# Unrolled programs with constant waits, and destination-logit rows fetched for 128 tiles by one indirect transfer

## What was changed

The four looping programs are written out straight: every wait is on a constant, and register-counted waits, the steps that settle them, and the copies of a pass's slice (`endS`, `relS`) go. Three-fold buffers are indexed by `k % 3`, a number of waits that others imply are left out, and some DVE steps of layer 1 stand in another order. POOL's 3224 gathers stay.

In layer 2 the 1612 SP loads of 512 bytes go. Instead SP writes a table `ldw` of 6273 rows, whose row n is the 128 logits from node n on, with one transfer from DRAM to DRAM (3.2 MB). POOL fetches 128 rows of it at once, one for each tile, by 13 indirect transfers among its gathers; the first stands behind the 13th gather of the layer and waits for the whole table. PE transposes the 128 rows, and ACT keeps the result in `ldT`, from which each half takes its 26 columns.

```diff
+K0 = PASSES * GROUPS
+HALVES = 2 * PASSES
+LISTS = -(-TILES // 128)
...
+    ldw = nc.dram_tensor("ldw", (NP - 127, 128), fp32, kind="Internal").ap()
...
-            a_pass(0)
-            with eng.Fori(1, PASSES) as i:
-                a_pass(i)
-            a_pass(PASSES, max(k for k, _ in stages))
+        def groups(stages):
+
+            for step in range(K0 + max(k for k, _ in stages)):
+                for k, f in stages:
+                    if 0 <= step - k < K0:
+                        f(step - k, (step - k) % GROUPS)
...
+        def lists_at(q):
+
+            return [c for c in range(LISTS) if max(-1, c * 128 // SC - 3) == q]
...
-            def load_group(i, s):
-                q = i * 2 + s
-                after(sp, lw_tr, q - 1)
-                settle(sp, "sp")
-                for c in range(2):
-                    at = bases(mybir.EngineType.SP, q * SC + c * HC, HC)
-                    for j in range(HC):
-                        sp.dma_start(LW[c * HC + j:c * HC + j + 1, s, :], ld_d[0:1, ds(at[j], 128)]).then_inc(lw_in[s], 16)
+            sp.dma_start(ldw[:, :], bass.AP(ld_d.tensor, 0, [[1, NP - 127], [1, 128]])).then_inc(ldw_in, 16)
+
+            def load_group(q, s):
                 after(sp, sq2_a, 2 * (q - 1))
-                settle(sp, "sp")
                 sp.dma_start(near[:, s, :], meta[0:1, ds(q * (SC * T), SC * T)].broadcast_to([128, SC * T])).then_inc(near_in[s], 16)
...
-            for q in range(PASSES * 2):
+            def window_list(c):
+
+                after(pool, lw_tr, c - 1)
+                pool.indirect_dma_start(LW[:, c % 2, :], None, ldw[:, :], bass.IndirectOffsetOnAxis(ap=bcol[:, c:c + 1], axis=0)).then_inc(lw_in[c % 2], 16)
+
+            for q in range(HALVES):
+                for c in lists_at(q):
+                    window_list(c)
                 for j in range(SC):
+                    if q == 0 and j == HC:
+                        pool.wait_ge(bcol_in, 32)
+                        pool.wait_ge(ldw_in, 16)
+                        for c in lists_at(-1):
+                            window_list(c)
                     if j % HC == 0:
                         after(pool, t_mm, (q - 2) * SC + j + HC)
-                        after(pool, z_mm, q - 1)
                     gather(G[:, q % 2 * SC + j, :], x1_tab[:, :], q * SC + j).then_inc(rows_landed[q % 2], 16)
...
+            def keep_windows(c):
+
+                n = min(128, TILES - c * 128)
+                act.wait_ge(lw_tr, c + 1)
+                nc.scalar.copy(ldT[:, c * 128:c * 128 + n], bank[7][:, 128:128 + n]).then_inc(ldt_ok, 1)
...
+            def tr_windows(c):
+                pe.wait_ge(lw_in[c % 2], c // 2 * 16 + 16)
+                after(pe, ldt_ok, c)
+                nc.tensor.transpose(bank[7][:, 128:256], LW[:, c % 2, :], ident[:, :]).then_inc(lw_tr, 1)
...
-            groups(dve, [(6, add_up(0)), (2, scan), (6, add_up(1)), (4, ends), (6, add_up(2)), (6, add_up(3))])
+            groups([(6, add_up(0)), (2, scan), (6, add_up(1)), (4, ends(0)), (6, add_up(2)), (4, ends(1)), (6, add_up(3)), (4, ends(2, 3))])
```

More of the change, by code:

```diff
@@ L153, in build @@
         inv = z([N])[0:1, :]
+        bcol = sb("bcol", [128, LISTS], i32)
+        ldT = endT
         dens = sb("dens", [128, N // RP])
@@ L161, in build @@
         sel = sb("sel", [128, SC])
-        endS = sb("endS", [128, 2, PASS])
-        relS = sb("relS", [128, 2, SC])
         carry = sb("carry", [128, 1])
@@ L183, in build @@
             "sc1_ok", "nm_ok", "lp_ok", "ls_ok", "cp_ok", "n1_t2", "x1t_ok", "ld_mm", "ldb_ok", "tab_out"))
-        cleared, ends_in, rel_in = sem("cleared"), sem("ends_in"), sem("rel_in")
-        lw_hi, lw_mid, z3_ok = sem("lw_hi"), sem("lw_mid"), sem("z3_ok")
+        cleared = sem("cleared")
+        lw_hi, lw_mid, z3_ok, ldt_ok, bcol_in, ldw_in = (sem(n) for n in ("lw_hi", "lw_mid", "z3_ok", "ldt_ok", "bcol_in", "ldw_in"))
         meta_in = [sem(f"meta_in{i}") for i in range(2)]
@@ L266, in by_block @@
             return a.rearrange("f (b q) -> f q b", b=SB)
[L268 to L273, removed]
         def stage(eng, unit, parity):
@@ L282, in stage, with lists_by @@
             return f
+        def lists_at(q):
+            return [c for c in range(LISTS) if max(-1, c * 128 // SC - 3) == q]
+        def lists_by(q):
+            return sum(len(lists_at(u)) for u in range(-1, q + 1))
         def part(s, k):
@@ L328, in _, with windows @@
             sp.wait_ge(list_tr, 3 * COLS)
-            def windows(i, g):
-                at = bases(mybir.EngineType.SP, i * PASS + g * GT, GT)
-                after(sp, x_mm, (i - 1) * GROUPS + g + 1)
-                settle(sp, "sp")
+            def windows(k, g):
+                at = bases(mybir.EngineType.SP, k * GT, GT)
+                after(sp, x_mm, k - GROUPS + 1)
                 for j in range(GT):
@@ L340, in spread @@
                 after(sp, scan_ok, (i - 1) * GROUPS + b)
-                after(sp, dist_ok, (i - 1) * GROUPS + b)
-                settle(sp, "sp")
                 for k in range(2):
@@ L345, in spread @@
                                  meta[k:k + 1, ds(i * (PASS * T) + a * CH, (b - a) * CH)].broadcast_to([128, (b - a) * CH])).then_inc(bc_in[half], 16)
[L347 to L357, removed]
+            for k in range(K0):
+                i, g = divmod(k, GROUPS)
+                if g in (0, 7):
+                    spread(i, g // 7)
+                windows(k, g)
             def store_tab(h, p, w):
@@ L375, in _ @@
             sp.wait_ge(ld_put[1], 16 * ODD)
-            def load_group(i, s):
-                q = i * 2 + s
-                after(sp, lw_tr, q - 1)
-                settle(sp, "sp")
-                for c in range(2):
-                    at = bases(mybir.EngineType.SP, q * SC + c * HC, HC)
-                    for j in range(HC):
-                        sp.dma_start(LW[c * HC + j:c * HC + j + 1, s, :], ld_d[0:1, ds(at[j], 128)]).then_inc(lw_in[s], 16)
+            sp.dma_start(ldw[:, :], bass.AP(ld_d.tensor, 0, [[1, NP - 127], [1, 128]])).then_inc(ldw_in, 16)
+            def load_group(q, s):
                 after(sp, sq2_a, 2 * (q - 1))
-                settle(sp, "sp")
                 sp.dma_start(near[:, s, :], meta[0:1, ds(q * (SC * T), SC * T)].broadcast_to([128, SC * T])).then_inc(near_in[s], 16)
                 after(sp, dif_ok, q - 1)
-                settle(sp, "sp")
                 sp.dma_start(mts[s][0:SC], meta[1:4, ds(q * (SC * T), SC * T)].rearrange("k (t e) -> t k e", e=T)).then_inc(meta_in[s], 16)
[L392 to L396, removed]
+            for q in range(HALVES):
+                load_group(q, q % 2)
             sp.wait_ge(sum_ok, TILES)
@@ L432, in _ @@
             nc.gpsimd.iota(iota_2[:, :, :], pattern=[[1, 128], [0, 2]], base=0, channel_multiplier=0, allow_small_or_imprecise_dtypes=True).then_inc(consts, 1)
+            nc.gpsimd.memset(bcol[:, :], 0).then_inc(pads, 1)
             nc.gpsimd.iota(neg_p, pattern=[[0, 1]], base=0, channel_multiplier=-1, allow_small_or_imprecise_dtypes=True).then_inc(consts, 1)
@@ L497, in _ @@
             pool.wait_ge(tab_out, 16 * STEPS)
-            for q in range(PASSES * 2):
-                for j in range(SC):
+            def window_list(c):
+                after(pool, lw_tr, c - 1)
+                pool.indirect_dma_start(LW[:, c % 2, :], None, ldw[:, :], bass.IndirectOffsetOnAxis(ap=bcol[:, c:c + 1], axis=0)).then_inc(lw_in[c % 2], 16)
+            for q in range(HALVES):
+                for c in lists_at(q):
+                    window_list(c)
+                for j in range(SC):
+                    if q == 0 and j == HC:
[3 more added lines that the diff above has]
+                            window_list(c)
                     if j % HC == 0:
                         after(pool, t_mm, (q - 2) * SC + j + HC)
-                        after(pool, z_mm, q - 1)
                     gather(G[:, q % 2 * SC + j, :], x1_tab[:, :], q * SC + j).then_inc(rows_landed[q % 2], 16)
@@ L521, in _ @@
                 act.dma_start(BE, be.rearrange("(n a) -> n a", a=1).broadcast_to([128, 1])).then_inc(weights_in, 16)
+            act.wait_ge(pads, 6)
+            with nc.allow_non_contiguous_dma(reason="one number for each tile"):
+                whole = (LISTS - 1) * 128
+                act.dma_start(bcol[:, 0:LISTS - 1], dst[0:whole * T].rearrange("(c p e) -> p c e", p=128, e=T)[:, :, 0]).then_inc(bcol_in, 16)
+                act.dma_start(bcol[0:TILES - whole, LISTS - 1:LISTS], bass.AP(dst.tensor, whole * T, [[T, TILES - whole], [1, 1]])).then_inc(bcol_in, 16)
             act.wait_ge(weights_in, 16 * 18)
@@ L546, in _, with distance, one_hot, relu @@
             keep_list(endT, 2)
[L549 to L555, removed]
+            def distance(k, g):
+                if g in (0, 7):
+                    act.wait_ge(bc_in[g // 7], k // GROUPS * 32 + 32)
```

(253 more changed lines are left out.)

## The program it belongs to

```python
# layer 1: edge network, maximum over the edges of each destination
h = x @ W1 + b1
e = concatenate([h[dst], h[src] - h[dst]])
m = relu(relu(e @ W2 + b2) @ W3 + b3)
x = layernorm(x + relu(segment_max(m, dst)))
# layer 2: attention, softmax over the edges of each destination
ld, ls = x @ we_dst, x @ we_src
logit = leaky_relu(ld[dst] + ls[src] + be)
ev = exp(logit - segment_max(logit, dst)[dst])
a = ev / segment_sum(ev, dst)[dst]
c = segment_sum((x @ w_proj + b_proj)[src] * a, dst)
h = relu(relu(concatenate([elu(c), x]) @ w1 + b1) @ w2 + b2)
x = layernorm(x + gamma * (h - mean(h, 0)) / sqrt(var(h, 0) + eps) + beta)
```

## Baseline

| what | value |
|---|---|
| time, median of 3 (lowest to highest) | 4382.87 us (4380.21 to 4383.76) |
| the profiled execution: its time, its span | 4384.04 us, 4382.3 us |
| busy PE / PEld / DVE / ACT / POOL | 71 / 57 / 57 / 36 / 71% |
| chain that ended last: POOL / PE / issue / DVE / DMA | 42 / 22 / 18 / 6 / 6% |
| granted TensorE clock, mean | 0.765 |
| DMA | 115 GB/s mean |

### One profiled run, no edit

The page is one execution under the profiler, slowest core; times in us unless marked ns, Lnnn a source line. Parts: engine busy times, 40 slices in busy tenths (PEclk is TensorE's granted clock), DMA queues, the critical chain, the costliest instruction groups (busy, mean ns, idle before and its releaser), DMA issues.

```text
span 4382.3 us, 92081 instructions
## 1 busy us (share of the span) xinstructions
PE 3113.3 (71%) x18203; PEld 2519.1 (57%) x18203; DVE 2490.7 (57%) x8082; ACT 1579.9 (36%) x2332; POOL 3113.1 (71%) x3276
## 2 busy tenths in 40 slices
PE   4699888888888888888645665655656656666556
PEld 3577777777777777777434444544544445444442
DVE  3466665656665665665745555555555555555556
ACT  2455444444444444544432222222222222222214
POOL 3777777777777777777477777777777777777740
PEclk9899999999999999999866655555566655555657
DMA  5655555555555555545133333333333333333310
GB/s 123 188 171 157 168 154 149 168 153 152 169 149 160 164 146 166 161 144 171 39 101 82 79 87 79 79 87 79 79 87 79 87 79 79 86 80 79 87 33 30
DMA packets 409473, 505.06 MB, mean 115 GB/s; under 512 B 101159, under 2 KB 330081, under 8 KB 409118
## 3 DMA queue, kind: packets, MB, share of 16 engines
q1 hardware_dynamic: 301598, 284.83, 20.8%
q0 software_dynamic: 104832, 216.49, 20.5%
q10 hardware_dynamic: 2690, 0.73, 0.1%
HBM read 486.41 MB, written 15.26 MB: 114 GB/s over the span
## 4 chain that ended last, share of the span: by engine, by line
POOL 42%; PE 22%; issue 18%; DVE 6%; DMA 6%; DVEq 3%; SPq 1%; ACT 1%; ACTq 0%; POOLq 0%
POOL G L472 42%; PE bank L753 3%; PE bank L864 3%; PE bank L754 3%; PE bank L775 3%; PE bank L760 3%; DMA G<-q_tab,srcT 2%; DMA G<-x_tab,srcT 2%; PE bank L766 2%; DVEq L248 1%; DVE Z L1129 1%; DVE accT L1008 1%; DVEq L203 1%; DVE Z L998 1%; PE bank L834 1%
## 5 line engine op out<-in xcount | busy, mean ns | idle before, releaser
L472 POOL DMA_INDIRECT G<-q_tab,srcT x1612 | 1532.1, 950 | 510.5 <-issue 481.3
L472 POOL DMA_INDIRECT G<-x_tab,srcT x1612 | 1526.1, 947 | 495.7 <-issue 478.1
L864 PE MATMUL bank<-Z,G 128*128 128x128 f32 x3224 | 905.3, 436 | 302.8 <-DVE Z L1129 284.2
L864 PEld LDWEIGHTS bank<-Z,G 128*128 128x128 f32 x3224 | 726.7, 295 | 445.9 <-issue 346.7
L1008 DVE TENSOR_TENSOR accT<-accT,bank 128x128 f32 x1612 | 450.1, 279 | 736.6 <-PE bank L775 597.0
L1129 DVE TENSOR_SCALAR Z<-iota,relS,evr 128x128 f32<-128x128 f32 x1612 | 578.8, 365 | 426.1 <-issue 264.8
L753 PE MATMUL bank<-ident,G 128*128 128x128 f32 x3224 | 650.0, 284 | 146.3 <-DMA G<-q_tab,srcT 98.6
L754 PE MATMUL bank<-Z 128*128 128x128 f32 x3224 | 641.5, 282 | 0.0
L753 PEld LDWEIGHTS bank<-ident,G 128*128 128x128 f32 x3224 | 509.1, 199 | 158.2 <-issue 157.6
L1137 DVE SCALAR_TENSOR_TENSOR Z<-Z,evr,bank 128x128 f32 x1612 | 554.1, 344 | 40.6 <-DVE Z L1137 24.9
L986 DVE TENSOR_TENSOR_SCAN Z<-Z,bank 128x512 f32<-128x512 bf16 x403 | 515.4, 1279 | 71.2 <-PE bank L760 54.3
(11 more groups left out here) (163 smaller groups left out, 2215.1 us busy)
## 6 DMA issues: line engine op xcount, KB each, us to landing
Z<-p_tab SPq DMA_DIRECT2D x1612, 64.0 KB
Z<-meta SPq DMA_DIRECT2D x62, 896.0 KB
Z<-meta SPq DMA_DIRECT2D x62, 832.0 KB
Z<-meta SPq DMA_DIRECT2D x62, 768.0 KB
G<-q_tab,srcT POOLq DMA_INDIRECT x1612
G<-x_tab,srcT POOLq DMA_INDIRECT x1612
Z<-ld_d SPq DMA_DIRECT2D x1612, 0.5 KB
x_tab<-X SPq DMA_DIRECT2D x13, 264.0 KB, 2.1
```

What stands on the lines that cost most here:

```text
L472: return pool.indirect_dma_start(to, None, of, bass.IndirectOffsetOnAxis(ap=srcT[:, t:t + 1], axis=0))
L864: nc.tensor.matmul(bank[u][:, 0:128], G[:, s * SC + j, 1:F + 1], EW[u], start=True, stop=True).then_inc(t_mm, 1)
```

## On the chip

The edit cost 3.7% of the run time.

The changed kernel took 4544.69 us (median of 8 runs, 4541.03 to 4547.12) against 4382.71 us before (median of 8, 4380.21 to 4383.83): 162.0 us slower, ratio 1.0369 with a 95% interval of 1.0358 to 1.0381. Its profiled execution took 4545.79 us, with a span of 4544.0 us.

The account below looks back on a forecast made before the run. The prediction took POOL (GpSimd) with its 3224 gathers to bound both layers. It summed 4383 + 16 for list transfers + 14 of waiting for the table - 2 at the drains = 4411 us, range 4394 to 4432 us.

Parts of the forecast that it names:

- GpSimd's gathers bound the kernel: Both layers: 3224 gathers on POOL, one per 1.254 us, take 4064 of the 4382 us.
- work taken from the other engines gives back little: Loops, register waits, slice copies and 1612 small loads off PE, ACT, DVE and SP: perhaps 2 us back where layers drain.
- the 13 list transfers add 16 us: Layer 2, POOL: thirteen more indirect transfers at 1.25 us each make 16 us.
- GpSimd would stand 7 to 25 us for the table: Start of layer 2: POOL waits for the table copy, landing between 2232 and 2250 us; 14 us in the likeliest case.
- 48 ns a packet: SP's queue: time of one packet on its engine, giving some 19 us for the copy of 6273 rows on 16 engines.
- 22 to 40 us: Start of layer 2: estimated time of the table copy beside running gathers.
- no second stall follows: Layer 2, after the table: consumers start later, but POOL's ring is filled later as well, so no second stall.
- the time could end no slower: Whole kernel: early copy and shorter drain, 4383 + 16 - 22 gives 4377 us; chances faster 0.07, within 0.2% 0.07.
- an early copy: Start of layer 2: the table copy lands before POOL needs it, so POOL does not wait.
- a drain of layer 1 cut by 22.5 us: End of layer 1: straight programs cut the whole 22.5 us that POOL waited for the layer to drain.
- the 2 us of the sum: Where the layers drain: perhaps 2 us given back by the work taken away, subtracted in the forecast.

## Looking back

### Why the prediction was wrong

**The main cause.** The kernel became 162 us slower because GpSimd, which bounds both layers, stood still once for 143.3 us, until a 3.3 MB table of shifted copies had been written. The copy ran on one DMA engine: its 6529 rows of 512 bytes went at 23.5 ns a row with a DMA share of 0.07, about 1/16, and its semaphore got a single update at the end. 6529 is a prime. With 6256 = 16 x 391 rows and nothing else changed, the semaphore got 16 updates, read as one from each of 16 engines, the wait was 2.6 us and the time 4398.4 us.

**That GpSimd's gathers bound the kernel, and that work taken from the other engines gives back little: right.** A gather and the issue before it took 1.25 us before and after. With the straight programs alone, and the small loads put back, the kernel took 4385.5 us against 4381.2 us: nothing gained, and no loss clear of the interval (ratio 0.9999 to 1.0018).

**That the 13 list transfers add 16 us: right.** Each was 0.94 us busy, and all but the first came after 0.30 us of issue. With the copy spread, 4381.2 us before + 16.3 us for the lists + 2.6 us of wait makes 4400 us, and 4398.4 us was measured. So the change costs time even without the long wait.

**That GpSimd would stand 7 to 25 us for the table: wrong, and this step alone missed the range.** The prediction took 48 ns a packet from SyncE's queue, whose transfers as a whole are mostly windows and broadcasts over 128 partitions, and divided 6273 rows by 16 engines: 19 us, and 22 to 40 us beside the gathers. The division by 16 failed: the copy ran on one engine, and GpSimd waited 143.3 us in place of 14. Nothing in the rows said on how many engines a transfer with so many rows outermost would run. The number of rows was wrong as well, 6529 in place of 6273, which on 16 engines would have been worth under 1 us. The pace of a row was no worse than taken (23.5 ns).

Where the copy did spread, with 6256 rows, 18.6 us passed from its issue to GpSimd's going on, close to the 19 us and below the 22 to 40 us of the estimate. That is in part luck: at 23.5 ns a row 16 engines need 9 us, and they were fully busy with gathers and the next loads too (DMA share 1.01).

The Trainium skill, page "DMA: Bandwidth & Descriptors", section "Why a DMA increments its semaphore by 16 and not by 1", says that the number of engines is the largest up to 16 that divides the slowest dimension of both access patterns. The trace agrees: 6529 rows went by 1 engine, 6264 = 12 x 522 by 12 and 6256 by 16. The 6273 = 9 x 697 rows that the prediction counted would have run on 9 engines by that rule. So the exact row count, looked at in this light, would have given the long wait.

**That no second stall follows: right.** After the table GpSimd waited for the matmuls that free its ring for 4.0 us in all, never over 0.3 us.

**That the time could end no slower, by an early copy and by a drain of layer 1 cut by 22.5 us: neither came.** GpSimd's wait at the drain was 20.1 us, 2.4 us less and near the 2 us of the sum, but what follows the last gather grew from 157.6 to 160.3 us.

### What to carry to other kernels

When one engine bounds the kernel, cost first what the change adds to that engine's queue, and each wait that it puts there: a single wait of 143.3 us weighed more than the 13 added transfers together (16 us). Before a transfer's bytes are divided by 16 engines, work out its outermost count from the kernel and look at its divisors: 6529 rows, a prime, made this copy's wait 143.3 us, 6264 rows 5.0 us and 6256 rows 2.6 us. So choose (or pad to) a count that splits evenly. In this profile the unsplit copy shows as a stretch in which the core is idle and the DMA share is 0.07, about 1/16.

### What the runs showed of the hardware that was not expected

A DRAM-to-DRAM transfer of 6529 rows of 512 bytes moved 22 GB/s, one row every 23.5 ns without a gap, while with 6256 rows all DMA traffic together made 291 GB/s. The next load in SyncE's queue was held up with it, for 154.6 us; with 6256 rows for 13.4 us.

And with the straight programs TensorE's granted clock in layer 2 was lower: from 2350 to 4200 us, before and then with the straight programs alone (us, then busy time of PE, PEld, DVE, ACT, POOL with the number of instructions, granted clock, DMA share, GB/s),

```profile
2350.00:4200.00 1850.00, 1121.90 (x5124) 883.98 (x5124) 1004.93 (x3759) 447.74 (x512) 1399.37 (x1480) 0.59 0.32 82
```

```profile
2350.00:4200.00 1850.00, 1228.64 (x5114) 914.45 (x5114) 1063.77 (x3694) 447.81 (x565) 1399.71 (x1478) 0.53 0.29 82
```

the mean went from 0.59 to 0.53 (0.5 is the lower level, 1.2 GHz) and TensorE's busy time from 1122 to 1229 us for nearly the same number of matmuls. Over the whole kernel it was 0.733 to 0.736 in ten runs, against 0.761 to 0.771 in fourteen of the kernel before. GpSimd, which bounds that stretch, did the same work in it (1399 us busy in both). Behind the last gather it no longer bounds: there the clock was 0.66 in place of 0.70, and the stretch took 160.4 in place of 157.6 us. What lowered the clock wasn't tried, and that it made the end longer isn't shown.
